# Stacking a second token group's q and k earlier, moving two weight splits, and rounding ternary weights by integer conversion

## The chip, the cores and the metric

The kernel runs as one program on all 8 NeuronCores of a Trainium2 chip, each core on its own eighth of the batch and with no exchange between cores. The metric is the time of the slowest core, in microseconds of device time; the median of the runs stands for a kernel.

## What is computed

`x` is 64 x 96 x 512 in float32. Three stages follow one another, and everything is wanted at float32 accuracy except the ternary weights, which are exactly -1, 0 or 1:

```
q, k, v = split(x, 3, axis=1)                        # 64 items, 32 channels, 512 tokens
w = softmax(einsum('bct,bcs->bts', q*s, k*s))        # 512 x 512 per item
h = einsum('bts,bcs->bct', w, v)                     # 64 x 32 x 512

y = layernorm(h)                                     # now 32 positions of width 512
q, k = rope(rmsnorm(y @ Wq.T)), rope(rmsnorm(y @ Wk.T)); v = y @ Wv.T      # 16 heads, 4 kv heads
h = h + softmax(mask(q k / sqrt(128))) v @ Wo.T

quantize(w) = clip(round(w / (mean(|w|) + eps)), -1, 1)
y = layernorm(h)
h = h + (sigmoid(y @ quantize(w1).T) * (y @ quantize(w2).T)) @ quantize(w3).T   # width 512 -> 1408 -> 512
```

## The kernel before

Each core has 8 items (M = 8), in two groups of 4 (GB = 4, NG = 2). The program is written out by hand: each engine has one list of instructions, and the engines meet only at semaphores, so the order in each list is fixed.

**Precision by parts.** A float32 operand is split into a high part (a copy rounded to the TensorE format fp32r, made by ScalarE) and a low part (raw minus high, made by VectorE or GpSimd), and products are added up over the parts. For the token attention, high and low parts of q and of k are stacked over 96 partitions in `QK[g]`, so that one matmul adds three products. Group 0 arrives from HBM already repeated three times (`thrice`, four loads of 384 KB, one per item) and is split in place: ScalarE rounds an item (L512, L514), GpSimd subtracts for items 1 and 2 (L378, L379), VectorE for item 0 and, between the maxima of item 0 and those of item 1, for item 3 (L772). Group 1 arrives once (`raw`, 512 KB, L297), is rounded by ScalarE (L516), subtracted by GpSimd (`split_low`, L330, L331), and then six SBUF to SBUF transfers of 256 KB stack the parts into `QK[1]` (`stack`, L271). PE's first matmul on group 1, `rows(4, 0)`, waits for all six (`stacked`). All six are issued by SyncE, behind the weight load `load_w(0)`.

**Token attention, per item m.** PE makes four row blocks of the scores (`rows`, L887) for VectorE to take maxima of (`maxima`, L605 to L609), PE turns the maxima (`turn_max`, L895), ScalarE puts them as two more rows of `QK` (`take_max`, L424), PE makes the four column blocks with the maxima subtracted (`cols`, L903), and ScalarE takes the exponential of each (`exps`, L428). GpSimd adds exponentials up (`sum_exps`, L341). PE runs two items ahead with `rows`. Behind the third `exps` of each item m ScalarE rounds a quarter of a weight chunk: all of chunk 0 in items 0 to 3 and all of chunk 1 in items 4 to 7 (`w_high_quarter`, L433). `weigh` (L913) and `total` (L927) multiply by v and sum.

**Between the token attention and the projections.** `finish_tokens(g)` (L616 to L621) divides on VectorE, `normalise` and `apply_norm` make `xn` (L625 to L632, with `inv_std` on GpSimd), `turn_x` (L936) transposes, `x_high` (L446, ScalarE) and `x_low` (L641, VectorE) split. `project(n, c)` (L952 to L954) takes 12 matmuls of 128 x 512 against weight chunk c in high and low parts. It waits for the low part of its chunk, which VectorE makes for chunks 0, 1, 3, 4, 5, 7, 9 (`w_low`, L670) and GpSimd for 2, 6, 8 (L350). Of the ten chunks five fit at a time (WSLOTS).

**Ternary weights.** Three matrices of 128 x 5632 per core in four chunks each. ScalarE sums absolute values (`abs_sum`, L463), PE and VectorE make 1/gamma (`invert_gamma`), ScalarE multiplies and adds 1.5 * 2^23, which rounds to a whole number (`round_`, L469), and VectorE subtracts that constant again and clips in two instructions (`clip`, L687 and L690). `up` (L1037, L1038) and `down` (L1051, L1052) are the products of the last stage.

## Time and profile before

| | before |
|---|---|
| median of 2 runs | 179.72 us (179.5 to 179.94) |
| the profiled execution's own time | 180.53 us |
| its span, slowest core (core 3) | 178.8 us |
| spans of the eight cores | 174.7 to 178.8 us |
| mean granted TensorE clock, core 3 | 0.933 |
| PE busy | 152.4 us (85%) |
| VectorE (DVE) busy | 122.0 us (68%) |
| ScalarE (ACT) busy | 111.7 us (62%) |
| GpSimd (POOL) busy | 83.8 us (47%) |
| end of the six clips in a row that stand ahead of `up` (VectorE's timeline) | 141.5 us |
| first matmul of `up`, L1037 (PE's timeline) | 144.39 us |

The span is the time from the first to the last instruction of a core; the execution's own time has 1.7 us around it. Busy shares are means over stages that differ, so they name no bound by themselves. All times of rows below are us from the start of the span of core 3, where no other core is named. A row of the timeline gives start, duration, engine, line, operation, what it writes and reads, how many instructions are merged, and in brackets the idle time before it and what ended that. "PEclk" is the granted TensorE clock as a share of 2.4 GHz.

### The profile page before, as it was taken

The numbers are of one execution on the slowest core, as the hardware profiler recorded it, in microseconds if no ns is written. First come the engines' busy times: TensorE is split into PE (matmuls) and PEld (weight loads), VectorE is DVE, ScalarE is ACT, GpSimd is POOL, SyncE is SP. The second block draws the span as 40 slices with busy tenths as digits, with TensorE's granted clock in tenths as the row PEclk, the third lists the DMA queues.
The fourth block names the chain that finished last, engine by engine and source line by source line (L and its number), as shares of the span: only waits on it lengthen the run. The fifth ranks groups of instructions, "written<-read, shape, count | busy, mean of one in ns | idle before, by whom it ended". The sixth has DMA issues, their size and how long they took to land.

```text
span 178.8 us, 2491 instructions; the slowest of 8 cores (174.7 to 178.8 us)
## 1 busy us (share of the span) xinstructions
PE 152.4 (85%) x898; PEld 106.2 (59%) x898; DVE 122.0 (68%) x200; ACT 111.7 (62%) x216; POOL 83.8 (47%) x55
## 2 busy tenths in 40 slices
PE   0408983999989999999999549999999998999992
PEld 0204532643322488788788348778878887889540
DVE  0649681686668989956499994798499646774611
ACT  2166590795777536997896385889389927547200
POOL 8069884696486995987589299000000010000000
PEclk9999998599999999999999975579978999999999
DMA  5896999920005099958475995130504400000011
GB/s 134 188 311 160 126 128 255 379 99 4 2 0 235 0 279 243 353 196 264 145 266 200 241 296 232 18 144 0 161 5 147 175 0 4 0 0 4 0 59 59
DMA packets 5788, 24.62 MB, mean 138 GB/s; under 512 B 784, under 2 KB 912, under 8 KB 4496
## 3 DMA queue, kind: packets, MB, share of 16 engines
q1 hardware_dynamic: 5776, 24.46, 47.4%
q8 instruction: 7, 0.11, 0.3%
q14 instruction: 5, 0.04, 0.1%
HBM read 22.36 MB, written 0.52 MB: 128 GB/s over the span
## 4 chain that ended last, share of the span: by engine, by line
PE 53%; issue 13%; DMA 10%; DVE 10%; POOL 6%; ACT 5%; SPq 0%; POOLq 0%; DVEq 0%
DMA qk_parts<-qk_raw 6%; PE proj L1037 5%; PE proj L1038 4%; PE proj L952 4%; DMA qk_thrice<-in_qk_thrice 4%; PE proj L954 4%; PE proj L953 4%; PE act_ring L903 4%; PE proj L983 3%; DVE scores_sb L701 3%; PE tok_den L996 3%; PE proj L887 3%; PE act_ring L1052 3%; PE act_ring L1051 3%; PE tok_den L997 3%
## 5 line engine op out<-in xcount | busy, mean ns | idle before, releaser
L605 DVE TENSOR_REDUCE tok_den<-proj 128x1 f32<-128x512 f32 x32 | 20.5, 691 | 12.0 <-PE proj L887 12.0
L887 PE MATMUL proj<-qk_parts 96*128 96x512 f32 x32 | 14.5, 550 | 15.1 <-DVE qk_parts L765 6.8
L428 ACT ACTIVATE exps<-act_ring 128x512 f32<-128x512 f32 x32 | 18.4, 596 | 13.8 <-PE act_ring L903 13.3
L345 POOL TENSOR_TENSOR rstd<-var,minus_half 128x1 f32<-128x1 f32 x4 | 4.7, 1165 | 35.2 <-DVE var L627 35.2
L1037 PE MATMUL proj<-x_hi,ternary 128*128 128x128 f16 (+1 forms) x120 | 19.8, 244 | 0.6 <-DVE x_lo L733 0.5
L952 PE MATMUL proj<-w_hi,x_hi 128*128 128x512 f32 x48 | 19.8, 412 | 0.3 <-issue 0.3
L1038 PE MATMUL proj<-x_lo,ternary 128*128 128x128 f16 (+1 forms) x120 | 19.7, 244 | 0.0
L954 PE MATMUL proj<-w_hi,x_lo 128*128 128x512 f32 x48 | 19.0, 396 | 0.0
L953 PE MATMUL proj<-w_lo,x_hi 128*128 128x512 f32 x48 | 18.9, 394 | 0.0
L887 PEld LDWEIGHTS proj<-qk_parts 96*128 96x128 f32 x32 | 8.0, 269 | 17.8 <-issue 8.3
L670 DVE TENSOR_TENSOR w_lo<-w_raw,w_hi 128x2048 fp32r<-128x2048 f32 x7 | 17.0, 2428 | 1.3 <-ACT w_hi L442 1.3
L341 POOL TENSOR_TENSOR exp_sums<-exp_sums,exps 128x512 f32<-128x512 f32 x12 | 15.3, 1275 | 5.3 <-ACT exps L428 4.4
L903 PE MATMUL act_ring<-qk_parts 98*128 98x512 f32 x32 | 16.4, 545 | 1.1 <-ACT exps L428 0.5
L469 ACT ACTIVATE ffn_raw<-ffn_raw,inv_gamma 128x1408 f32<-128x1408 f32 x12 | 17.1, 1462 | 0.0
L463 ACT ACTIVATE ternary<-ffn_raw 128x1408 f16<-128x1408 f32 x12 | 16.7, 1389 | 0.2 <-DMA ffn_raw<-in_w_ffn 0.2
L350 POOL TENSOR_TENSOR w_lo<-w_raw,w_hi 128x2048 fp32r<-128x2048 f32 x3 | 15.9, 5307 | 0.7 <-ACT w_hi L442 0.7
L455 ACT ACTIVATE squares<-proj 128x128 f32<-128x128 f32 x40 | 10.7, 302 | 8.1 <-PE proj L954 8.1
L442 ACT CAST w_hi<-w_raw 128x2048 fp32r<-128x2048 f32 x8 | 15.4, 1924 | 0.0
L359 POOL TENSOR_TENSOR roped<-rope_cos,rope_sin 128x512 f32<-128x512 f32 x8 | 12.3, 1549 | 5.5 <-DVE rope_sin L655 5.5
L903 PEld LDWEIGHTS act_ring<-qk_parts 98*128 98x128 f32 x32 | 6.9, 226 | 12.7 <-ACT exps L428 9.2
L341 POOL TENSOR_TENSOR exp_sums<-exps 128x512 f32<-128x512 f32 x8 | 11.3, 1415 | 4.8 <-ACT exps L428 4.8
L983 PE MATMUL proj<-probs_t,v 32*128 32x128 f32 x64 | 9.6, 359 | 4.2 <-DVE probs_t L713 4.2
(134 smaller groups left out, 348.2 us busy)
## 6 DMA issues: line engine op xcount, KB each, us to landing
w_raw<-in_w_attn SPq DMA_DIRECT2D x10, 1024.0 KB, 7.3
ffn_raw<-in_w_ffn SPq DMA_DIRECT2D x12, 704.0 KB, 11.1
qk_thrice<-in_qk_thrice SPq DMA_DIRECT2D x4, 384.0 KB, 8.4
qk_parts<-qk_high SPq DMA_DIRECT2D x4, 256.0 KB, 6.5
qk_raw<-in_qk SPq DMA_DIRECT2D x1, 512.0 KB, 10.9
qk_parts<-qk_raw SPq DMA_DIRECT2D x2, 256.0 KB, 10.1
v_t<-in_v_t SPq DMA_DIRECT2D x2, 256.0 KB, 10.4
out<-ffn_raw SPq DMA_DIRECT2D x2, 256.0 KB, 2.0
```

Source lines behind the costliest of these rows:

```text
L341: nc.gpsimd.tensor_tensor(SUM[m][:, :], before[:, :], exp_tile(m, i)[:, :], ALU.add).then_inc(summed, 1)
L428: nc.scalar.activation(exp_tile(m, i)[:, :], bank[:, :], ACT.Exp, scale=TOK_SCALE).then_inc(ring_read, 1)
L469: nc.scalar.activation(raw_ffn[w][:, chunk(c)], raw_ffn[w][:, chunk(c)], ACT.Copy, bias=MAGIC, scale=inv_gamma[:, w:w + 1]).then_inc(round ...
L605: ins = nc.vector.reduce_max(row_max[:, m, 2 * half + i:2 * half + i + 1], PB[2 * half + i][:, :], AX.X)
L670: nc.vector.tensor_tensor(w_lo[s][:, :], w_raw[s][:, :], w_hi[s][:, :].bitcast(FP32), ALU.subtract).then_inc(w_split[j], 1)
L887: ins = nc.tensor.matmul(PB[t][:, :], QK[g][0:PARTS, 0, b, t * P:(t + 1) * P], QK[g][0:PARTS, 1, b, :], start=True, stop=True)
L903: nc.tensor.matmul(bank[:, :], QK[g][:, 1, b, i * P:(i + 1) * P], QK[g][:, 0, b, :], start=True, stop=True).then_inc(ring_full, 1)
L952: nc.tensor.matmul(bank[:, :], xh[n][:, k, :], high, start=(k == 0), stop=False)
L953: nc.tensor.matmul(bank[:, :], xh[n][:, k, :], low, start=False, stop=False)
L954: ins = nc.tensor.matmul(bank[:, :], xl[n][:, k, :], high, start=False, stop=(k == KD - 1))
L1037: nc.tensor.matmul(dst, w, x2h[:, k, n0 * P:n1 * P], start=(k == 0), stop=False)
L1038: ins = nc.tensor.matmul(dst, w, x2l[:, k, n0 * P:n1 * P], start=False, stop=(k == KD - 1))
```

## The change

- The load of `raw` (group 1's q and k) moves to second place in SyncE's list, ahead of items 1 to 3 of group 0. ScalarE rounds it right behind item 0 and ahead of items 1 to 3. GpSimd subtracts it (`split_low`) ahead of items 1 and 2 of group 0, and waits for that subtraction to be done.
- The six stacking transfers are shared out: SyncE issues three, ScalarE issues three, two of them between its copy of `raw` and its copies of items 1 to 3, the third after these. SyncE's `load_w(0)` goes behind its three.
- Weight chunk 0 is rounded in quarters in items 4 to 7; items 0 to 3 have no quarter. Chunk 1 is rounded whole after the last item, ahead of chunk 2 and of `x_high(0)`.
- VectorE: `w_low(0)` moves from ahead of `finish_tokens(0)` to behind `apply_norm(0)`, and `w_low(1)` from there to behind `finish_tokens(1)`, ahead of `normalise(1)`.
- PE: `turn_max(0)` goes ahead of `rows(1, 0)`.
- `round_` is gone. The first `clip` instruction multiplies by 1/gamma, takes the minimum with 1 and writes int16; the second reads the int16, takes the maximum with -1 and writes float16.

```diff
+        def put(engine, third, of, src):
+            rows = slice(third * CH, (third + 1) * CH)
+            engine.dma_start(QK[1][rows, of, :, :].bitcast(FP32), src[:, of, :]).then_inc(stacked, DMA)
...
                 sp.wait_ge(qk_high, 1)
-                put(0, 0, high)
-                put(1, 0, high)
-                put(0, 1, high)
-                put(2, 1, high)
-                sp.wait_ge(q_low, 1)
-                put(2, 0, raw)
+                put(sp, 1, 0, high)
+                put(sp, 2, 1, high)
                 sp.wait_ge(k_low, 1)
-                put(1, 1, raw)
+                put(sp, 1, 1, raw)
...
             for b in range(GB):
                 sp.dma_start(thrice[:, b, :, :], thrice_in[:, b]).then_inc(thrice_loaded[b], DMA)
                 if b == 0:
+                    sp.dma_start(raw[:, :, :], qk_in).then_inc(qk_loaded, DMA)
                     sp.dma_start(ident[:, :], ident_in).then_inc(ident_loaded, DMA)
-            sp.dma_start(raw[:, :, :], qk_in).then_inc(qk_loaded, DMA)
+            stack()
             load_w(0)
-            stack()
...
+            pool.wait_ge(const_set, NG)
+            split_low()
+            pool.wait_ge(k_low, 1)
             for b in (1, 2):
                 pool.wait_ge(qk_rounded, b + 1)
...
-            split_low()
             pool.wait_ge(ones_set, 2)
...
-            def round_(w, c):
-                act.wait_ge(inv_set, w + 1)
-                nc.scalar.activation(raw_ffn[w][:, chunk(c)], raw_ffn[w][:, chunk(c)], ACT.Copy, bias=MAGIC,
-                                     scale=inv_gamma[:, w:w + 1]).then_inc(rounded, 1)
...
                     nc.scalar.copy(QK[0][0:PARTS, 0, b, :], thrice[:, b, 0, :]).then_inc(qk_rounded, 1)
+                    act.wait_ge(qk_loaded, DMA)
+                    nc.scalar.copy(high[:, :, :].bitcast(F32R), raw[:, :, :]).then_inc(qk_high, 1)
+                    act.wait_ge(qk_high, 1)
+                    put(act, 0, 0, high)
+                    put(act, 0, 1, high)
                 else:
                     nc.scalar.copy(QK[0][0:PARTS, :, b, :], thrice[:, b, :, :]).then_inc(qk_rounded, 1)
-            act.wait_ge(qk_loaded, DMA)
-            nc.scalar.copy(high[:, :, :].bitcast(F32R), raw[:, :, :]).then_inc(qk_high, 1)
+            act.wait_ge(q_low, 1)
+            put(act, 2, 0, raw)
             take_max(0)
...
-                        w_high_quarter(m // KD, m % KD)
+                        if m >= GB:
+                            w_high_quarter(0, m - GB)
                         if m + 1 < M:
                             take_max(m + 1)
+            w_high(1)
             w_high(2)
             x_high(0)
...
                 n = FFN_CHUNKS * w + c + 1
-                dve.wait_ge(rounded, n)
-                nc.vector.tensor_scalar(tern[:, w, chunk(c)], raw_ffn[w][:, chunk(c)], -MAGIC, 1.0, ALU.add, ALU.min
+                dve.wait_ge(inv_set, w + 1)
+                whole = tern[:, w, chunk(c)].bitcast(I16)
+                nc.vector.tensor_scalar(whole, raw_ffn[w][:, chunk(c)], inv_gamma[:, w:w + 1], 1.0, ALU.mult, ALU.min
                                         ).then_inc(topped, 1)
                 dve.wait_ge(topped, n)
-                nc.vector.tensor_scalar(tern[:, w, chunk(c)], tern[:, w, chunk(c)], -1.0, None, ALU.max
-                                        ).then_inc(tern_done, 1)
+                nc.vector.tensor_scalar(tern[:, w, chunk(c)], whole, -1.0, None, ALU.max).then_inc(tern_done, 1)
...
-            w_low(0)
             finish_tokens(0)
             normalise(0, h1[0][:, :], 1.0)
...
             apply_norm(0, h1[0][:, :], xn[:, :], xn_done)
-            w_low(1)
+            w_low(0)
             x_low(0)
             finish_tokens(1)
+            w_low(1)
             normalise(1, h1[1][:, :], 1.0)
...
             rows(0, 0)
             rows(0, 1)
+            turn_max(0)
             rows(1, 0)
-            turn_max(0)
             rows(1, 1)
```

The calls of `round_` in ScalarE's list, twelve roundings in all, are left out of the diff above; all are removed.

## Rows read from the trace of the kernel before

**Rows 1.** Timeline of PE, around the first matmul on group 1.
```profile
25.50 1.04 PE L903 MATMUL act_ring<-qk_parts 98*128 98x512 f32 x2 [0.22 <-ACT qk_parts L424]
29.57 1.22 PE L887 MATMUL proj<-qk_parts 96*128 96x512 f32 x2 [3.03 <-DMA qk_parts<-qk_raw]
```

**Rows 2.** Windows: length, busy PE, PEld, DVE, ACT, POOL, then PEclk, DMA share, GB/s.
```profile
17.00:29.50 12.50, 8.19 (x25) 4.27 (x24) 8.09 (x18) 7.66 (x14) 10.88 (x9) 1.00 1.05 136
29.70:36.50 6.80, 6.80 (x20) 4.04 (x21) 4.12 (x8) 4.13 (x8) 3.81 (x3) 0.51 1.05 379
...
101.00:105.00 4.00, 0.00 (x0) 0.00 (x0) 3.90 (x10) 3.87 (x5) 2.57 (x2) 0.95 1.00 272
105.00:114.00 9.00, 8.95 (x68) 7.69 (x68) 5.38 (x6) 5.45 (x8) 6.57 (x2) 0.50 0.52 189
```

**Rows 3.** Timeline of SyncE's queue: the first four stacking transfers.
```profile
14.99 2.53 SPq L271 DMA_DIRECT2D qk_parts<-qk_high  x4
```

**Rows 4.** Timeline of PE on core 1, the same first matmuls on group 1.
```profile
27.57 0.73 PE L887 MATMUL proj<-qk_parts 96*128 96x512 f32 x2 [2.50 <-DMA qk_parts<-qk_raw]
```

**Rows 5.** Timeline of ScalarE, from the first loads to x_high(0).
```profile
9.44 1.04 ACT L514 CAST qk_parts<-qk_thrice 96x1024 fp32r<-96x1024 f32 x1 [4.07 <-DMA qk_thrice<-in_qk_thrice]
...
12.47 1.05 ACT L514 CAST qk_parts<-qk_thrice 96x1024 fp32r<-96x1024 f32 x1 [0.28 <-DMA qk_thrice<-in_qk_thrice]
...
36.86 0.57 ACT L424 CAST qk_parts<-act_ring 2x512 fp32r<-2x512 f32 x1
...
56.11 1.89 ACT L442 CAST w_hi<-w_raw 128x2048 fp32r<-128x2048 f32 x1
58.43 0.59 ACT L446 CAST x_hi<-proj 128x512 fp32r<-128x512 f32 x1 [0.42 <-PE proj L936]
```

**Rows 6.** Groups by line on ScalarE, costliest first.
```profile
L428 ACT ACTIVATE exps<-act_ring 128x512 f32<-128x512 f32 x32 | 18.4, 596 | 13.8 <-PE act_ring L903 13.3
L469 ACT ACTIVATE ffn_raw<-ffn_raw,inv_gamma 128x1408 f32<-128x1408 f32 x12 | 17.1, 1462 | 0.0
```

**Rows 7.** Timeline of VectorE: item 3's split, then the weight splits.
```profile
13.55 3.17 DVE L772 TENSOR_TENSOR qk_parts<-qk_thrice,qk_parts 32x512 fp32r<-32x512 f32 x2 [2.68 <-ACT qk_parts L514]
...
47.83 2.28 DVE L670 TENSOR_TENSOR w_lo<-w_raw,w_hi 128x2048 fp32r<-128x2048 f32 x1
...
57.60 2.28 DVE L670 TENSOR_TENSOR w_lo<-w_raw,w_hi 128x2048 fp32r<-128x2048 f32 x1
...
60.40 0.70 DVE L616 STREAM_TRANSPOSE den_t<-proj 128x512 f32<-128x512 f32 x1
...
62.90 0.70 DVE L625 BATCH_NORM_STATS2 stats<-h 128x6 f32<-128x512 f32 x1
...
67.03 0.55 DVE L632 TENSOR_SCALAR xn<-h,mv,rstd 128x512 f32<-128x512 f32 x1 [0.53 <-POOL rstd L345]
...
71.66 0.68 DVE L641 TENSOR_TENSOR x_lo<-proj,x_hi 128x512 fp32r<-128x512 f32 x1
```

**Rows 8.** Timeline of GpSimd: the splits of weight chunks 2 and 6.
```profile
58.08 6.28 POOL L350 TENSOR_TENSOR w_lo<-w_raw,w_hi 128x2048 fp32r<-128x2048 f32 x1 [0.69 <-ACT w_hi L442]
...
94.02 5.07 POOL L350 TENSOR_TENSOR w_lo<-w_raw,w_hi 128x2048 fp32r<-128x2048 f32 x1
```

**Rows 9.** Timeline of PE: first matmuls of project(0, 0) and of project(1, 0).
```profile
60.58 0.47 PE L952 MATMUL proj<-w_hi,x_hi 128*128 128x512 f32 x1 [0.33 <-issue]
...
72.44 0.47 PE L952 MATMUL proj<-w_hi,x_hi 128*128 128x512 f32 x1
```

**Rows 10.** Windows, the last stage; columns as in rows 2.
```profile
151.00:170.00 19.00, 18.89 (x187) 15.28 (x186) 12.28 (x19) 9.23 (x14) 0.00 (x0) 1.00 0.01 2
```

**Rows 11.** Groups by line on VectorE, from 100 us on: the clips.
```profile
L687 DVE TENSOR_SCALAR ternary<-ffn_raw 128x1408 f16<-128x1408 f32 x12 | 10.6, 884 | 1.6 <-ACT ffn_raw L469 1.6
L690 DVE TENSOR_SCALAR ternary<-ternary 128x1408 f16<-128x1408 f16 x12 | 6.3, 527 | 0.4
```

**Rows 12.** Timeline of VectorE: the scaling of the first scores.
```profile
94.65 4.99 DVE L701 TENSOR_TENSOR scores_sb<-scores_sb,rms_inv 128x512 f32<-128x512 f32 x1
```

More of the change, by code:

```diff
@@ L22 @@
 F16 = mybir.dt.float16
+I16 = mybir.dt.int16
 ALU = mybir.AluOpType
@@ L61 @@
 NBANKS = 4
-MAGIC = 1.5 * 2.0 ** 23
 GATES = ((0, 4, 0, 1), (4, 5, 0, 2), (5, 7, 0, 2), (7, 9, 0, 2), (9, 11, 0, 2), (0, 4, 1, 2))
@@ L220, in program @@
         x2n_done, x2h_done = sem("x2n_done"), sem("x2h_done")
-        abs_summed, inv_set, rounded, topped, tern_done = (sem("abs_summed"), sem("inv_set"), sem("rounded"),
-                                                           sem("topped"), sem("tern_done"))
+        abs_summed, inv_set, topped, tern_done = sem("abs_summed"), sem("inv_set"), sem("topped"), sem("tern_done")
         gate_full, tanhed, gated, hid_hi, hid_lo = sem("gate_full"), sem("tanhed"), sem("gated"), sem("hid_hi"), sem("hid_lo")
@@ L267, in stack @@
             def stack():
-                def put(third, of, src):
-                    rows = slice(third * CH, (third + 1) * CH)
-                    sp.dma_start(QK[1][rows, of, :, :].bitcast(FP32), src[:, of, :]).then_inc(stacked, DMA)
                 sp.wait_ge(qk_high, 1)
-                put(0, 0, high)
-                put(1, 0, high)
-                put(0, 1, high)
-                put(2, 1, high)
-                sp.wait_ge(q_low, 1)
-                put(2, 0, raw)
+                put(sp, 1, 0, high)
+                put(sp, 2, 1, high)
                 sp.wait_ge(k_low, 1)
-                put(1, 1, raw)
+                put(sp, 1, 1, raw)
             def load_w(j):
@@ L557, in _ @@
             take_turned(1, 3)
-            round_(0, 0)
             w_high(8)
@@ L565, in _ @@
             w_high(9)
-            round_(0, 1)
-            round_(0, 2)
-            round_(0, 3)
             abs_sum(1, 0)
@@ L576, in _ @@
             for c in range(FFN_CHUNKS):
-                round_(1, c)
-            for c in range(FFN_CHUNKS):
                 abs_sum(2, c)
@@ L581, in _ @@
             x2_high(1)
-            round_(2, 0)
             hidden_high(0)
-            round_(2, 1)
             for s in range(1, len(GATES)):
@@ L587, in _ @@
                 hidden_high(s)
-                if s in (1, 4):
-                    round_(2, 2 + s // 4)
         @block.vector
```

## The prediction, made before the changed kernel ran

> **What bounds the kernel now.** I read the spans and clocks of the cores first: all eight run the same course within 4.1 us, and core 3 is the slowest at 178.8 us. Busy shares come next, and they mislead here: PE is busy 85% of the span, but its order of work meets a few waits, and what a stage is worth depends on the wait that ends last in it. So I went through the timelines engine by engine, in three stretches.
>
> The first is the token attention. PE makes its last column block of group 0 that it can make ahead at 25.50, is done at 26.54, and then sits until 29.57 for the stacked parts of group 1 [rows 1]. The reader should see two things. The stacking is not only late, it is slow: SyncE issues the first four transfers from 14.99 on [rows 3], and between 17.0 and 29.5 the DMA engines are fully busy at 136 GB/s, where they move 379 GB/s in the next stretch [rows 2]. And the wait costs more than its 3.03 us: from 29.7 to 36.5 the granted clock is 0.51 of 2.4 GHz, which is its lower level, and the pair of row blocks takes 1.22 us [rows 1, 2]. On core 1, whose wait was 2.50 us, the same pair took 0.73 us [rows 4].
>
> The second stretch is the start of the projections, 60.58 to 72.44 and beyond [rows 9]. Here PE runs without a gap, because the weight splits were made in time: chunk 0's low part at 47.83, while VectorE waited for sums anyway, and chunk 1's at 57.60, while ScalarE rounded x [rows 7]. The third is the last stage, where PE is busy 18.89 of 19.0 us [rows 10]: nothing that ScalarE or VectorE saves there shortens it.
>
> **The change, part by part.** First the start. `raw` arrives second. The second load of before arrived at 9.44 [rows 5]; this one is a third larger, so I take 9.8. ScalarE then spends 1.04 on it (it has a few more partitions and as many columns as an L514 copy), 2 x 0.63 = 1.3 on issuing two transfers (2.53 us for four on SyncE, rows 3), and 3 x 1.05 on items 1 to 3: item 3 is rounded at 9.8 + 1.0 + 1.3 + 3.1 = 15.2, where before it was at 12.47 + 1.05 = 13.5 [rows 3, 5]. Behind that rounding stands VectorE's split of item 3, and behind that the maxima of item 1, so group 0 starts 1.7 us later [rows 7]. GpSimd puts two subtractions of `raw` ahead of items 1 and 2; PE's `rows(1, 0)` waits for them, but not longer than VectorE does, so this is covered by the 1.7. `turn_max(0)` ahead of `rows(1, 0)` only moves ScalarE's input earlier, and ScalarE is at its copies: nothing. The quarters taken out of items 0 to 3 stood ahead of `take_max` and are worth about 0.3 us before PE comes to group 1. PE would then reach it at 26.5 + 1.7 - 0.3 = 27.9.
>
> Are the stacked parts there? ScalarE's and SyncE's first transfers are issued at about 11, and the first bytes followed 2 us behind the issue before (14.99 to 17.0). The six took from 17.0 to 29.5, 12.5 us, at full DMA share [rows 2]. By this row they end at about 13 + 12.5 = 25.5, two queues or one. That is 2.4 us ahead of PE, so the wait goes. The weight load and the v loads now stand behind them and are needed later than 30.
>
> On the queues the Trainium skill says (DMA: Bandwidth & Descriptors, Issuing engines are not separate DMA queues) that DMAs of several engines run on the same 16 DMA engines and that only issue time is saved. The saturated share in rows 2 agrees; a doubled rate would give about 19 instead of 25.5, and the sum would be the same, because PE comes at 27.9 either way.
>
> What is gained by the time of `take_max(4)`: before, it ran 7.3 us behind PE's resumption (29.57 to 36.86) [rows 1, 5]. At the upper clock and without a quarter, ScalarE sets the pace: five exponentials and one more `take_max` at 0.60 each are 3.6, and the first column block and the turning of item 3's maxima, 1.2, come ahead [rows 6]. So 27.9 + 4.8 = 32.7 instead of 36.9: **-4.2**. Bounds: if PE stays at the lower level the 7.3 remain, 27.9 + 7.3 = 35.2, or -1.7; if items 1 to 3 arrive so that only 1 us is lost, -4.8. From item 4 on the list is as before (quarter included), so the gain is carried to the end of the attention.
>
> Then the projections, in times of the trace of before. ScalarE now has two 1.89 copies from 56.2 on, chunk 1's ahead of chunk 2's, so `x_high(0)` begins at 60.0 and not at 58.43 [rows 5]. VectorE's `w_low(0)` lies beside it (57.7 to 60.0), for nothing. `x_low(0)` ends at 60.0 + 0.6 + 0.7 = 61.3, and project(0, 0) starts there, not at 60.58 [rows 9]: +0.8. Its 12 matmuls took 2.8 us, so PE is through at 64.2. Chunk 1's low part is late next: `finish_tokens(1)` comes first, 60.40 to 62.86 before, 2.5 us [rows 7], so it can start at 63.8. But GpSimd's split of chunk 2 now starts at 60.0, and these two do not run side by side: GpSimd's took 6.28 us from 58.08, and VectorE's from 57.60 held it up until 59.88, which leaves 4.5 of its own [rows 7, 8]. It ends at 64.6, VectorE's at 66.9. So project(0, 1) starts at 67.0 and PE waits 2.8 us; before, it started at 60.58 + 2.8 = 63.4. **+3.6.** Nothing makes this good: `normalise(1)` stands behind the split, `xn(1)` comes at 70.7 instead of 67.03 and `x_low(1)` ends at 76.1 instead of 72.34, where project(1, 0) started at 72.44 [rows 7, 9]. That is **+3.7** by VectorE's list, the same amount by another way. Bounds: without the wait for GpSimd and without ScalarE's 1.5, the 2.3 us of one split alone; with 0.8 more, 4.5.
>
> The Trainium skill has the same for the two engines (SBUF, Who interferes with whom): a VectorE instruction with two SBUF inputs and a GpSimd instruction reading SBUF hold a shared port in turn. By it the wait is whole, as in the sum.
>
> The new wait of 2.8 us is about as long as the one removed (3.03), so the clock can fall again: core 3 and its 3.03 paid, core 1 and its 2.50 did not [rows 1, 2, 4]. At the lower level for 6.8 us PE loses up to 3.4; VectorE's lateness covers 0.4 of it, leaving 3.0. If the stretch begins inside the wait, less. I take **+2.0**, between 0 and 3.0.
>
> The integer rounding takes 12 x 1.46 = 17.1 us from ScalarE [rows 6], none of it on the path: PE is full in the last stage [rows 10], and until then ScalarE waits for PE. The two clip instructions cost 0.88 and 0.53 [rows 11]. No row has an int16 tile; the nearest is float16, of the same width, so I take 0.53 again and with it 0 for the edit. Bound above: at the 1.33 ns per element of the 0.68 us `x_low` over 512 [rows 7] the second instruction takes 1.87, 1.3 more for each of the six clips that end at 141.5; they would end at 149.5, and `up`, which waits for them, started at 144.39 (both in the table): 5.1. Below nothing: no gain, since nobody waits for a clip before.
>
> **The sum:** 178.8 - 4.2 + 3.7 + 2.0 = 180.3 us of span, 182.0 with the 1.7 around it; the profiled execution stands 0.8 above the median of its runs, so **181.2 us**, against 179.72.
>
> **Rivals.**
> - *The clock holds through the new wait*: 181.2 - 2.0 = **179.2**. For it: core 1. Against: the wait is 0.3 longer, and ahead of it PE has just 2.8 us of matmuls behind another pause of 1 us. Chance 0.22.
> - *Faster: the port order at the first scores turns round.* VectorE's scaling took 4.99 us at 94.65 because GpSimd's split of chunk 6, begun at 94.02, held the port; an instruction of that shape takes 0.68 [rows 7, 8, 12]. PE stood from 101 to 105, and then ran 9 us at the lower level [rows 2]. If GpSimd comes 0.63 us later against VectorE, 4.3 us go, and of the 9 us a third if the clock then holds (an estimate between none and half): 181.2 - 7.3 = **173.9**. It decides from a shift of 0.63 us. Against: both hang on the same rope of project(1, 3), so they shift together, and nothing of the change lies between them. Chance 0.10.
> - *Slower: the stacking is late after all.* The transfers that ScalarE issues go on a second queue beside the loads of items 2 and 3. If those come 2.4 us later or the stacking does, PE waits again at group 1 and keeps the lower level: the gain falls from 4.2 to 0 or so, **185.4**. For it: the DMA engines are full. Against: 2.4 us of room. Chance 0.14.
> - *Slower: int16 runs element by element.* The bound above: 181.2 + 5.1 = **186.3**. For it: no row has the type. Against: the float16 clip of the same width took 0.53. Chance 0.06.
>
> The forecast itself has 0.48, and its own range, by the bounds of its terms, is 179.5 to 184.
>
> **How the numbers follow.** About 2% (3.6 us) is what a measurement of this kernel tells from no change: 176.1 and 183.3 are the edges. Faster: the port case, 0.10, and 0.02 of the clock case. Slower: the two slower cases except a fifth, 0.16, and 0.08 of the forecast's upper end, 0.24. The rest, 0.64, is within 2%. The range runs from 177.4, where the clock case with the larger first gain ends, to 184.6; it leaves out the port case and most of the late stacking.
>
> **What would show it.** Right, step by step: the first `rows` on group 1 follow their predecessor at about 27.9 with no wait for a DMA; rates there at the upper level, and `take_max(4)` at 32 to 33; `x_high(0)` behind two 1.9 us copies; a gap on PE of 2 to 3.5 us between the first 12 matmuls of L952 to L954 and the next, ended by VectorE's split; the granted clock at its lower level behind it; clips of 0.9 and 0.5. Wrong: a DMA wait ahead of group 1; no gap behind the first projection; a gap at 101 that is gone; an int16 clip over 1 us.

## The result and the profile after

| | before | after |
|---|---|---|
| median | 179.74 us (17 runs, 178.67 to 180.73) | 182.1 us (18 runs, 179.72 to 183.69) |
| profiled execution, its span on core 3 | 180.53, 178.8 us | 181.72, 179.9 us |
| spans of the cores | 174.7 to 178.8 us | 177.4 to 179.9 us |
| ScalarE, GpSimd busy | 111.7, 83.8 us | 95.2, 78.7 us |

The ratio of comparable runs is 1.0094, 95% interval 1.0065 to 1.0123: 1.7 us slower, measurable, and within the 2% called the same. The forecast was 181.2.

Comparisons leave out executions with a die at a lower clock or more than 1.5% above their kernel's fastest (the kernel after then has a median of 181.6 us), and as that leaves none of the kernel before on the chip of e5 to e8 (184.5 us and more), these four have no ratio and stand against the 179.7 us that it has elsewhere. The kernel after spreads more widely than the kernel before: by the medians of the table the difference is 2.4 us and not 1.7, still within the 2%.

Line numbers are those of the kernel after: `rows` is L878, `cols` L894, `take_max` L422, the projections L943 to L945, `turn_x` L927, VectorE's weight split L660, GpSimd's L346, the stacking transfers L265.

The first stretch. Timeline of PE, core 3, around the first matmul on group 1, answering to [rows 1]:

```profile
27.67 0.50 PE L894 MATMUL act_ring<-qk_parts 98*128 98x512 f32 x1
28.55 0.73 PE L878 MATMUL proj<-qk_parts 96*128 96x512 f32 x2 [0.39 <-DMA qk_parts<-qk_raw]
```

The 3.03 us wait is 0.39 us, and the pair of row blocks takes 0.73 and not 1.22: the clock stays at its upper level. Timeline of ScalarE, answering to [rows 5]:

```profile
8.83 1.04 ACT L507 CAST qk_high<-qk_raw 128x1024 fp32r<-128x1024 f32 x1 [2.89 <-DMA qk_raw<-in_qk]
...
14.75 1.04 ACT L512 CAST qk_parts<-qk_thrice 96x1024 fp32r<-96x1024 f32 x1 [1.39 <-DMA qk_thrice<-in_qk_thrice]
15.82 0.57 ACT L422 CAST qk_parts<-act_ring 2x512 fp32r<-2x512 f32 x1
...
33.60 0.57 ACT L422 CAST qk_parts<-act_ring 2x512 fp32r<-2x512 f32 x1 [0.33 <-PE act_ring L886]
...
52.88 3.69 ACT L440 CAST w_hi<-w_raw 128x2048 fp32r<-128x2048 f32 x2
56.47 0.58 ACT L444 CAST x_hi<-proj 128x512 fp32r<-128x512 f32 x1
```

`take_max(4)` runs at 33.60, 3.3 us earlier than at 36.86. But the row at 52.88 is new: two whole weight copies in a row stand ahead of `x_high(0)`. The stack itself arrived late; chain of waits, core 3:

```profile
14.75 0.01 ACT qk_parts L512
14.76 13.75 DMA qk_parts<-qk_raw
28.51 0.04 issue
28.55 0.73 PE proj L878 x2
```

ScalarE's third transfer, issued at 14.76, took 13.75 us to land.

The second stretch. Timeline of PE, core 3, L943 alone, which is the first of the three matmuls of each step; shown are steps of the first three projections, four steps in each, answering to [rows 9]:

```profile
57.88 0.47 PE L943 MATMUL proj<-w_hi,x_hi 128*128 128x512 f32 x1 [0.86 <-DVE x_lo L631]
...
60.05 0.39 PE L943 MATMUL proj<-w_hi,x_hi 128*128 128x512 f32 x1
63.45 0.50 PE L943 MATMUL proj<-w_hi,x_hi 128*128 128x512 f32 x1 [2.56 <-DVE w_lo L660]
64.25 0.39 PE L943 MATMUL proj<-w_hi,x_hi 128*128 128x512 f32 x1
65.10 0.63 PE L943 MATMUL proj<-w_hi,x_hi 128*128 128x512 f32 x1
66.38 0.63 PE L943 MATMUL proj<-w_hi,x_hi 128*128 128x512 f32 x1
67.66 0.63 PE L943 MATMUL proj<-w_hi,x_hi 128*128 128x512 f32 x1
68.60 0.39 PE L943 MATMUL proj<-w_hi,x_hi 128*128 128x512 f32 x1
```

PE runs out of split weights after the first projection and waits 2.56 us. Behind it two steps (65.10 to 66.38 to 67.66) are 1.28 us apart, where those of the first projection are 0.70 apart: the lower clock, as the windows of PE on core 3 (columns as in [rows 2]) say:

```profile
62.00:65.00 3.00, 1.55 (x6) 1.33 (x7) 2.93 (x5) 0.07 (x1) 0.51 (x1) 0.96 1.01 172
65.00:68.00 3.00, 3.00 (x8) 2.32 (x8) 2.48 (x3) 0.10 (x1) 2.02 (x1) 0.50 1.00 287
68.00:71.00 3.00, 3.00 (x15) 2.36 (x14) 2.37 (x7) 1.14 (x9) 1.98 (x2) 0.97 1.02 327
```

Why the split is late stands in VectorE's timeline and, in the second fence, GpSimd's, answering to [rows 7, 8]:

```profile
57.09 0.69 DVE L631 TENSOR_TENSOR x_lo<-proj,x_hi 128x512 fp32r<-128x512 f32 x1 [0.44 <-ACT x_hi L444]
57.69 0.71 DVE L606 STREAM_TRANSPOSE den_t<-proj 128x512 f32<-128x512 f32 x1
...
60.19 3.21 DVE L660 TENSOR_TENSOR w_lo<-w_raw,w_hi 128x2048 fp32r<-128x2048 f32 x1
```

```profile
56.65 4.61 POOL L346 TENSOR_TENSOR w_lo<-w_raw,w_hi 128x2048 fp32r<-128x2048 f32 x1 [2.48 <-ACT w_hi L440]
```

Chunk 1's split stands behind the second `finish_tokens`, begins at 60.19 and ends 3.21 later instead of 2.28, because GpSimd's split runs until 61.26.

The rest. The scaling of the first scores is as slow as in [rows 12], and the clips, last two rows, take 0.94 and 0.53 (groups by line of VectorE) where [rows 11] has 0.88 and 0.53:

```profile
96.32 4.99 DVE L692 TENSOR_TENSOR scores_sb<-scores_sb,rms_inv 128x512 f32<-128x512 f32 x1
```

```profile
L679 DVE TENSOR_SCALAR ternary<-ffn_raw,inv_gamma 128x1408 int16<-128x1408 f32 x12 | 11.3, 943 | 0.0
L682 DVE TENSOR_SCALAR ternary<-ternary 128x1408 f16<-128x1408 int16 x12 | 6.3, 527 | 0.4
```

**Where the time went.** One core misleads when others differ by 4 us, so I took six points from the timelines of all eight cores and wrote down the median over the cores (us):

| kernel | `take_max(0)` | `take_max(4)` | first projection | `turn_x(1)` | first `weigh_values` | end of PE |
|---|---|---|---|---|---|---|
| before | 14.32 | 35.62 | 59.60 | 68.06 | 104.12 | 173.55 |
| after | 15.81 | 33.11 | 57.38 | 69.70 | 105.75 | 175.12 |
| e1 | 14.10 | 35.37 | 59.09 | 67.53 | 103.60 | 172.82 |
| e2 | 13.95 | 35.05 | 59.62 | 71.60 | 107.65 | 177.25 |
| e3 | 15.50 | 32.44 | 56.36 | 64.82 | 100.87 | 170.47 |
| e4 | 15.44 | 33.05 | 57.31 | 68.59 | 104.64 | 174.16 |
| e5 | 15.26 | 32.36 | 56.62 | 68.84 | 100.69 | 170.81 |
| e7 | 15.23 | 33.02 | 57.25 | 70.07 | 106.11 | 175.50 |
| e8 | 15.54 | 32.95 | 56.91 | 65.36 | 97.19 | 167.69 |
| e9 | 15.50 | 32.79 | 56.70 | 65.17 | 96.99 | 166.74 |

After against before: 2.2 us gained up to the first projection, 3.9 lost between it and `turn_x(1)` (12.32 instead of 8.46), nothing behind it (36.05 and 36.06, then 69.37 and 69.43). That is +1.6 at the end of PE, and +1.7 was measured.

### The profile page after: what moved, and what is told of

Read it like the earlier page. It is cut to its first block, busy times and chain, and to the rows that moved or that the text cites. A ratio compares the mean times of both kernels' runs of the same rounds, so it can differ in the third digit from the quotient of the medians.

```text
span 179.9 us, 2479 instructions; the slowest of 8 cores (177.4 to 179.9 us)
## 1 busy us (share of the span) xinstructions
PE 150.8 (84%) x898; PEld 105.4 (59%) x898; DVE 122.7 (68%) x200; ACT 95.2 (53%) x201; POOL 78.7 (44%) x55
## 4 chain that ended last, share of the span: by engine, by line
PE 50%; DMA 14%; DVE 14%; issue 12%; ACT 7%; SPq 1%; POOLq 0%; POOL 0%; DVEq 0%
DMA qk_parts<-qk_raw 8%; DMA qk_thrice<-in_qk_thrice 6%; PE proj L1028 4%; PE proj L1029 4%; PE proj L943 4%; PE proj L945 4%; PE proj L944 4%; PE act_ring L894 4%; PE proj L974 3%; ACT w_hi L440 3%; DVE scores_sb L692 3%; PE tok_den L987 3%; PE act_ring L1043 3%; PE act_ring L1042 3%; PE tok_den L988 2%
## 5 line engine op out<-in xcount | busy, mean ns | idle before, releaser
L943 PE MATMUL proj<-w_hi,x_hi 128*128 128x512 f32 x48 | 20.6, 428 | 3.4 <-DVE w_lo L660 2.6
L878 PE MATMUL proj<-qk_parts 96*128 96x512 f32 x32 | 12.8, 500 | 12.4 <-DMA ident<-in_identity 9.4
L945 PE MATMUL proj<-w_hi,x_lo 128*128 128x512 f32 x48 | 19.6, 409 | 0.0
L944 PE MATMUL proj<-w_lo,x_hi 128*128 128x512 f32 x48 | 19.4, 405 | 0.0
L660 DVE TENSOR_TENSOR w_lo<-w_raw,w_hi 128x2048 fp32r<-128x2048 f32 x7 | 17.3, 2470 | 1.3 <-ACT w_hi L440 1.3
L440 ACT CAST w_hi<-w_raw 128x2048 fp32r<-128x2048 f32 x9 | 17.2, 1923 | 0.0
L878 PEld LDWEIGHTS proj<-qk_parts 96*128 96x128 f32 x32 | 7.2, 239 | 14.8 <-DMA ident<-in_identity 9.4
L894 PE MATMUL act_ring<-qk_parts 98*128 98x512 f32 x32 | 14.8, 491 | 1.0 <-ACT exps L426 0.7
L346 POOL TENSOR_TENSOR w_lo<-w_raw,w_hi 128x2048 fp32r<-128x2048 f32 x3 | 14.2, 4747 | 2.5 <-ACT w_hi L440 2.5
L355 POOL TENSOR_TENSOR roped<-rope_cos,rope_sin 128x512 f32<-128x512 f32 x8 | 10.3, 1294 | 9.1 <-DVE rope_sin L645 9.1
L943 PEld LDWEIGHTS proj<-w_hi,x_hi 128*128 128x128 f32 x48 | 9.4, 196 | 6.9 <-DVE w_lo L660 3.0
L894 PEld LDWEIGHTS act_ring<-qk_parts 98*128 98x128 f32 x32 | 6.5, 208 | 11.7 <-ACT exps L426 8.8
L1028 PEld LDWEIGHTS proj<-x_hi,ternary 128*128 128x128 f16 x120 | 11.7, 98 | 1.7 <-DVE x_lo L724 0.7
## 6 DMA issues: line engine op xcount, KB each, us to landing
v_t<-in_v_t SPq DMA_DIRECT2D x2, 256.0 KB, 15.2
```

The source lines that it names most:

```text
L440: nc.scalar.copy(w_hi[s][:, :], w_raw[s][:, :]).then_inc(w_high_done, 1)
L660: nc.vector.tensor_tensor(w_lo[s][:, :], w_raw[s][:, :], w_hi[s][:, :].bitcast(FP32), ALU.subtract).then_inc(w_split[j], 1)
L878: ins = nc.tensor.matmul(PB[t][:, :], QK[g][0:PARTS, 0, b, t * P:(t + 1) * P], QK[g][0:PARTS, 1, b, :], start=True, stop=True)
L894: nc.tensor.matmul(bank[:, :], QK[g][:, 1, b, i * P:(i + 1) * P], QK[g][:, 0, b, :], start=True, stop=True).then_inc(ring_full, 1)
L943: nc.tensor.matmul(bank[:, :], xh[n][:, k, :], high, start=(k == 0), stop=False)
L944: nc.tensor.matmul(bank[:, :], xh[n][:, k, :], low, start=False, stop=False)
```

## The experiments

My theory is the prediction's: an early second group is worth about 3 us, the late weight splits cost a wait and a fallen clock, and the integer rounding does nothing. The rival is that the early group itself gives its gain back later. Four runs on that (e1 to e4), then three on what makes the stack late (e6, e7, e10) and three on the stall at the first scores (e5, e8, e9). No run makes the early group quite alone: e3 has the integer rounding too, which e1 puts at nothing, and its quarters stand in new places.

**e1, the integer rounding alone**, on the kernel before: `round_` out, the two clips of the change in.

```diff
-                dve.wait_ge(rounded, n)
-                nc.vector.tensor_scalar(tern[:, w, chunk(c)], raw_ffn[w][:, chunk(c)], -MAGIC, 1.0, ALU.add, ALU.min
+                dve.wait_ge(inv_set, w + 1)
+                whole = tern[:, w, chunk(c)].bitcast(I16)
+                nc.vector.tensor_scalar(whole, raw_ffn[w][:, chunk(c)], inv_gamma[:, w:w + 1], 1.0, ALU.mult, ALU.min
```

> The kernel before with the integer rounding alone: ScalarE's twelve roundings (1.46 us each, 17.1 us together) go and VectorE's two clip instructions round and clip through int16. Theory A (the prediction's): nothing on the path changes, TensorE is full in the last stage and the first clips wait for nobody; 179.7 us, ratio 1.00 within 0.003, the int16 clips 0.9 and 0.5 us. Theory B (int16 runs element by element): the second instruction takes about 1.9 us instead of 0.53 and the first up-projection starts up to 5 us later; 181 to 185 us. Theory C (ScalarE's roundings did hold something up): faster by 1 us or more.

Ratio 0.9983, interval 0.9953 to 1.0012. Clips 944 and 527 ns. Theory A: 17.1 us of ScalarE's work are worth at most 0.5% here, and nothing that can be told from zero.

**e2, the moved weight splits alone**, on the kernel before.

```diff
-                        w_high_quarter(m // KD, m % KD)
+                        if m >= GB:
+                            w_high_quarter(0, m - GB)
...
+            w_high(1)
             w_high(2)
...
-            w_low(0)
             finish_tokens(0)
...
-            w_low(1)
+            w_low(0)
             x_low(0)
             finish_tokens(1)
+            w_low(1)
```

> The kernel before with the moved weight splits alone: chunk 0's high part in quarters of items 4 to 7, chunk 1's behind the attention, VectorE's low parts behind the first normalisation and behind the second finish. Theory A: TensorE waits about 2.6 us (2.56 in the changed kernel) between the first and the second projection, its clock falls behind that wait for some us, and project(1, 0) begins 3.7 to 5 us later than before against the end of the attention; 183.4 to 184.7 us, and with it the early start of group 1 must be worth -3.2 us by itself. Theory B (what is lost in the changed kernel is lost by the early group or by the integer rounding, and this order is neutral): 179.7 us, no wait above 1 us between the first projections.

184.4 us, ratio 1.0274, interval 1.0237 to 1.0310. Timeline of PE on core 2 (here the projection is L954):

```profile
60.06 0.47 PE L954 MATMUL proj<-w_hi,x_hi 128*128 128x512 f32 x1 [0.86 <-DVE x_lo L643]
...
65.63 0.50 PE L954 MATMUL proj<-w_hi,x_hi 128*128 128x512 f32 x1 [2.54 <-DVE w_lo L672]
66.44 0.63 PE L954 MATMUL proj<-w_hi,x_hi 128*128 128x512 f32 x1
67.72 0.63 PE L954 MATMUL proj<-w_hi,x_hi 128*128 128x512 f32 x1
```

The same wait and the same fallen clock come without the early group. By the table `take_max(4)` to the first projection is 0.6 us longer than before (the two copies ahead of `x_high(0)`), the first projection to `turn_x(1)` 3.5, `take_max(0)` is 0.4 earlier, and the other stretches are within 0.2. That makes 3.7 at the end of PE. The whole lost 4.9, as the slowest core counts: core 0 stays at the lower clock from about 65 to 71.5 and takes 14.1 us from the first projection to `turn_x(1)`, where the other seven take 11.3 or 12.8. Theory A, and the rival is out for this part. The run moves ScalarE's and VectorE's work together; which of the two alone would make the wait is not tested.

**e3, the early group with the weights split in time**, on the kernel after: all eight quarters in items 4 to 7, two in each, and VectorE's splits where they stood before.

```diff
-                        if m >= GB:
-                            w_high_quarter(0, m - GB)
+                    if m >= GB and i in (0, 2):
+                        done = 2 * (m - GB) + i // 2
+                        w_high_quarter(done // KD, done % KD)
...
-            w_high(1)
             w_high(2)
...
+            w_low(0)
             finish_tokens(0)
...
             apply_norm(0, h1[0][:, :], xn[:, :], xn_done)
-            w_low(0)
+            w_low(1)
             x_low(0)
             finish_tokens(1)
-            w_low(1)
```

> The changed kernel, but with both weight chunks split in time again: ScalarE makes two quarters in each of items 4 to 7 (chunk 0 in items 4 and 5, chunk 1 in items 6 and 7, each quarter 0.61 us; it waits 0.8 to 2.1 us in each of items 5 to 7 for TensorE), none behind the attention; VectorE's low part of chunk 0 stands ahead of the first finish, where it waited 3.60 us for TensorE, and chunk 1's behind apply_norm(0). Theory A (the two effects are separate): the 3.2 us of the early group stay and the wait of 2.56 us ahead of the second projection and the fallen clock go; 176.0 to 177.0 us, ratio to before 0.98 to 0.985. Theory B (what the early group gains is given back later in any case, by waits on transfers, GpSimd or the rope): 179 to 181 us. Item 4 may take 0.6 us longer, since ScalarE is without slack there.

177.8 us, ratio 0.9902, interval 0.9871 to 0.9932: faster than both kernels, though against before by less than 2%. The first projection is reached without a wait for data, and the stretch to `turn_x(1)` is back at 8.46. PE on core 3, first matmul of the first and of the second projection, 2.87 us apart, which is the first one's own length:

```profile
56.03 0.47 PE L943 MATMUL proj<-w_hi,x_hi 128*128 128x512 f32 x1 [0.34 <-issue]
...
58.90 0.39 PE L943 MATMUL proj<-w_hi,x_hi 128*128 128x512 f32 x1
```

The gain of 3.2 us at the first projection is still 3.1 at the end of PE, so the rival is out here too. The time itself missed the expected 176 to 177 by 0.8. The cores are spread wider: most spans are 172.6 to 175.6, but core 2 needs 176.9, and the slowest core counts. Its matmuls keep a slow pace until 35 us; PE on core 2, where on core 3 the same pair took 0.62 to 0.66 from 23.5 on:

```profile
32.93 1.05 PE L878 MATMUL proj<-qk_parts 96*128 96x512 f32 x2
35.47 0.63 PE L878 MATMUL proj<-qk_parts 96*128 96x512 f32 x2
```

The granted clock's row reads 1.00 there. All cores of all kernels begin at this pace; in the kernel after the last of them has left it by 27.4 us, and core 6 of the kernel before left it only at 37. What sets that pace I did not test.

**e4, idle matmuls in the wait**, on the kernel after. They add ten matmuls whose result nobody reads.

```diff
             project(0, 0)
+            scrap = enter("turn", 0, 0)
+            for _ in range(10):
+                nc.tensor.matmul(scrap[:, :], xh[0][:, 0, :], w_hi[0][:, 0:512], start=True, stop=True)
             project(0, 1)
```

> The changed kernel with ten idle matmuls of 128x512 on TensorE between the first and the second projection, written to a bank whose next use starts anew: TensorE is busy through the wait for VectorE's low part (2.56 us), and the wait for the weights is as long as ever. Theory A (the pause also costs clock): the granted clock keeps its upper level there, matmuls behind stay at 0.23 us apart instead of 0.43, and project(1, 0) starts about 1.3 us earlier; 180.4 us, against about 181.7 for the changed kernel. Theory B (the late split alone costs, VectorE's list is the pace whatever TensorE's clock): no change against the changed kernel, 181.7 us.

PE on core 3 (L1084 is the filler):

```profile
58.95 2.49 PE L1084 MATMUL act_ring<-w_hi,x_hi 128*128 128x512 f32 x10
61.66 0.50 PE L943 MATMUL proj<-w_hi,x_hi 128*128 128x512 f32 x1 [0.22 <-DVE w_lo L660]
...
67.37 0.60 PE L927 MATMUL proj<-ident,xn 128*128 128x128 f32 x4
```

From the second projection to `turn_x(1)` it is 5.71 us, and 7.25 in the kernel after on this core. So the fallen clock cost 1.54 us and the wait 2.8. In the kernel after all eight cores wait 2.53 to 2.56; from the first projection to `turn_x(1)` three of them (0, 1, 5) take 11.2 us and five 12.8; here all eight take 11.3. The median of the comparable runs is 180.8, against 181.6 of the kernel after (ratio to before 1.0081, interval 1.0042 to 1.0120), and by the two intervals against before that 0.8 is not separate. The traces decide for theory A: with TensorE kept busy no core has the 12.8 us any more, and in the median over the cores `turn_x(1)` comes 1.1 us earlier than in the kernel after.

**e5, one line of GpSimd's list**, on the kernel after.

```diff
             add_rope(1, 3)
-            w_low(6)
             add_rope(1, 4)
+            w_low(6)
             inv_rms_q(1)
             w_low(8)
```

> The changed kernel with one line moved: GpSimd's split of weight chunk 6 (5.08 us from 95.68) stands behind its last rope instead of ahead of it. It tests the price that the prediction's rival of the port order put on that stall. Theory A (VectorE's scaling of the first scores, 4.99 us at 96.32 where the same shape takes 0.69 later, is held up by that split, and TensorE's pause of 4.16 us and its 9 us at the lower clock hang on it): the scaling takes 0.7 us, the pause shrinks by 4 us or goes, the clock keeps its upper level; 174.5 to 177.7 us, 4 to 7 less than the changed kernel. Theory B (the pause is only moved, since output(0) now waits for the split of chunk 6): 180 to 182 us.

The four comparable runs: 176.9, 177.0, 178.5 and 178.7 us, so 177.8 in the middle, about 3.8 less than the kernel after has on other chips. VectorE on core 6, then GpSimd, then PE:

```profile
97.46 0.69 DVE L692 TENSOR_TENSOR scores_sb<-scores_sb,rms_inv 128x512 f32<-128x512 f32 x1
```

```profile
102.21 4.99 POOL L346 TENSOR_TENSOR w_lo<-w_raw,w_hi 128x2048 fp32r<-128x2048 f32 x1
107.17 5.49 POOL L367 TENSOR_TENSOR rms_inv<-mean_sq,minus_half 128x16 f32<-128x16 f32 x1
112.09 4.87 POOL L346 TENSOR_TENSOR w_lo<-w_raw,w_hi 128x2048 fp32r<-128x2048 f32 x1
```

```profile
117.01 0.79 PE L987 MATMUL tok_den<-w_hi,ctx_hi 128*128 128x512 f32 x1 [4.50 <-POOL w_lo L346]
```

The scaling takes 0.69 instead of 4.99, PE's pause of 4.16 us ahead of the first `weigh_values` goes, and that matmul comes 4.2 us earlier (31.85 instead of 36.05 behind `turn_x(1)`). Then another pause of 4.50 us stands where none was: the output projection now comes before GpSimd's split of chunk 8 is done, which stands behind the rms. Both theories have a part: the 4.2 are real, and what more was expected, from the clock, was lost again at the next wait: behind it the same matmuls take 0.63 us where they took 0.40 ahead of it. The Trainium skill (SBUF — State Buffer, Who interferes with whom) says that a VectorE instruction with two SBUF inputs and a GpSimd instruction reading SBUF exclude each other, and that the one issued first holds the shared port for its whole length. The rows agree: GpSimd's split began at 95.68 and the scaling at 96.32 in the kernel after, 0.64 later.

**e6, all six transfers on SyncE's queue**, on the kernel after.

```diff
-                    put(act, 0, 0, high)
-                    put(act, 0, 1, high)
...
-            put(act, 2, 0, raw)
...
+                put(sp, 0, 0, high)
                 put(sp, 1, 0, high)
+                put(sp, 0, 1, high)
                 put(sp, 2, 1, high)
+                sp.wait_ge(q_low, 1)
+                put(sp, 2, 0, raw)
```

> The changed kernel with all six stacking transfers issued by SyncE, ahead of the first weight load, and none by ScalarE. Theory A (the order in the queue decides: in the changed kernel ScalarE's third transfer, issued at 14.76 and landed at 28.5, shares the DMA engines with the 1 MB of weights that SyncE issued behind its own): the six land at 26 to 27.5, ScalarE has 1.5 us more room, so items 1 to 3 are rounded earlier, and group 1 is reached without a wait; 180.5 to 181.5 us. Theory B (two queues are needed, issue time decides): the six land at 29.5 or later and TensorE waits 1 us and more at group 1 on all cores; 182.5 to 185 us.

**e7, the loads behind the stack held back**, on the kernel after.

```diff
             stack()
+            sp.wait_ge(stacked, 6 * DMA)
             load_w(0)
```

> The changed kernel with SyncE waiting until all six stacked parts have landed before it issues the first weight load and what follows. Theory A (the loads behind take DMA bandwidth from the stacking): the parts land at about 26 instead of 28.5, no core waits at group 1 (0.28, 0.39 and 1.04 us on three cores of the changed kernel), TensorE's times ahead of it do not change; 181.2 to 181.7 us, 0.4 less at most. Theory B (the stacking is bounded by its own 2 KB rows into 32 partitions): the parts land at 28 to 28.5 as before, and the v loads come 3 us later, which nobody notices before about 38; no change.

These two are read from the traces; e7 has one comparable time, 181.2 us, and e6 none (184.5 to 186.2 us), so whether one queue is faster in the whole stays open. SyncE on core 6 of e7 could issue the weight load, and so had all six parts, at 23.85:

```profile
12.60 0.55 SPq L265 DMA_DIRECT2D qk_parts<-qk_raw x1
23.85 0.35 SPq L283 DMA_DIRECT2D w_raw<-in_w_attn x1
```

Windows on the same core: the DMA engines are idle from 22 on (columns as in [rows 2]; DMA share and GB/s last).

```profile
17.00:22.00 5.00, 3.06 (x9) 1.49 (x8) 4.90 (x9) 1.16 (x3) 2.64 (x2) 1.00 0.98 130
22.00:25.50 3.50, 3.50 (x11) 2.46 (x10) 2.16 (x4) 2.51 (x5) 2.54 (x2) 1.00 0.05 12
```

In e6, core 3, the issues and, for all transfers into `qk_parts`, the time from issue to landing (from the view of that tile):

```profile
L265 SPq DMA_DIRECT2D qk_parts<-qk_high x4: 578/592/639, 9.3 to 11.3; - x4
L265 SPq DMA_DIRECT2D qk_parts<-qk_raw x2: 586/590/594, 11.9 to 12.5; - x2
DMA to landing us min/median/max: 5.7/7.1/8.9
```

The last was issued at 12.5 and none took more than 8.9, so they had landed by about 21.5. Core 3 is the best of e6. Over its eight cores the last of the six lands at 21.5 to 25.5, in e7 at 19.4 to 24.2, and in the kernel after at 25.4 to 29.7. No core of either run waited at group 1. Theory A holds in both, and more strongly than I had it: without the loads beside it the stack is through at 24.2 on the latest core, and it was the company of SyncE's loads that made it 28.5. e7 has two queues as well, so it is not the second queue's speed but its place: ScalarE's third transfer was issued at 14.76, when SyncE had put 1 MB of weights and 0.5 MB of v behind its own three, and the two queues were served side by side. The Trainium skill says how that is shared (DMA: Bandwidth & Descriptors, Queues, rings and completion order): each DMA engine takes packets in turn from the queue rows that have work. The 13.75 us of that transfer on core 3, against at most 8.9 in one queue on the same core, agree with it; on the other cores of e6 the longest took 9.2 to 12.7.

**e8, e3 and e5 together.**

> The kernel with the early second group and both weight chunks split in time, with GpSimd's split of chunk 6 behind its last rope as well. Theory A (the three effects are separate and add): 177.8 us less 4 to 7, that is 171 to 174 us, ratio to before 0.95 to 0.97. Theory B: the pause is only moved, 176.5 to 178.5 us.

Three comparable runs, 174.2, 174.4 and 176.1 us: just above theory A's 171 to 174 and below theory B's 176.5 to 178.5. End of PE 167.69, 5.9 less than before: 2.7 from the stretch up to the first projection, 4.2 from the scores, 1.1 given back later. The same new wait, PE on core 3:

```profile
111.67 0.79 PE L987 MATMUL tok_den<-w_hi,ctx_hi 128*128 128x512 f32 x1 [4.49 <-POOL w_lo L346]
```

and VectorE beside GpSimd's split, which began at 106.76: the second clip takes 4.70 where it had 0.53.

```profile
107.30 4.70 DVE L682 TENSOR_SCALAR ternary<-ternary 128x1408 f16<-128x1408 int16 x1
```

**e9, chunk 8 ahead of the rms** in GpSimd's list, on e8 (`w_low(8)` and `inv_rms_q(1)` change places).

> The kernel of e8 with GpSimd's split of chunk 8 ahead of the second group's rms instead of behind it: in e8 TensorE waited 4.49 us in the first output projection for that split, which ran from 106.76. Theory A (the split is just late by its place): it runs from 101.8 and ends at 106.5 to 107, where TensorE needs it at 107; the 4.5 us go and 169.5 to 171 us are left, against 174.3 for e8. Theory B (VectorE and GpSimd share more than they can do there, and the next split or VectorE's context parts, 0.69 us each without a neighbour, are late instead): 172.5 to 174.5 us.

PE on core 3:

```profile
107.14 0.50 PE L987 MATMUL tok_den<-w_hi,ctx_hi 128*128 128x512 f32 x1 [1.37 <-POOL w_lo L346]
110.66 0.50 PE L987 MATMUL tok_den<-w_hi,ctx_hi 128*128 128x512 f32 x1 [1.42 <-DVE w_lo L660]
117.33 0.93 PE L974 MATMUL proj<-probs_t,v 32*128 32x128 f32 x7 [0.87 <-DVE probs_t L704]
```

One wait of 4.49 became three of 3.66 together. 175.3 us (three comparable runs, 174.0 to 175.5), ratio to before 0.9722, interval 0.9657 to 0.9786. The middle time is above the range of either theory; the rows speak for theory B. VectorE is held up beside GpSimd in both kernels (its split of chunk 7 takes 5.89 us here and 5.88 in e8, a clip then 2.90 and 4.70), and once chunk 8 is ready, VectorE's own split of chunk 9 is what the output projection waits for next. e9 is the fastest kernel with an interval against before; from e8, which ran on another chip, it can't be told apart.

**e10, e9 with one queue for the stack.**

> The kernel of e9 with all six stacking transfers on SyncE's queue, ahead of the weights. Theory A (in one queue the six are moved before the loads behind them): the DMA engines are through with them by 22, where with two queues the last of them lands at 28.5; ScalarE, which issues none, rounds item 3 some 0.5 us earlier; no core waits at group 1. TensorE came there with a wait of 1.0 us at most, so the time is 0 to 1 us lower than e9's. Theory B (the second queue is what makes the stack early): the parts land at 29.5 or later and all cores wait for them, 1 to 3 us slower than e9.

Its single comparable time is 173.2 us. No core waits at group 1, where on two cores of e9 the wait was 0.87 and 1.09 and on one of them (core 7) the lower clock followed. The last of the six lands at 22.2 to 26.2 over the cores, 24.9 to 30.5 in e9. That agrees with theory A, though 22 was too early; for the time it is thin ground, one run.

## Why the prediction held, and where it missed

- **Start 1.7 us later.** `take_max(0)` came 1.5 us later over the cores, 0.5 on core 3, and PE was ready for group 1 1.7 us later over the cores and at 28.16 on core 3, for the 27.9 of the sum. So the size was right, but not the reason: I had item 3's rounding end at 15.2 because of ScalarE's own work; it ended at 15.79, and ScalarE had stood idle for DMA twice, 1.50 and 1.39 us, while items 1 to 3 arrived. The profile showed one thing that I had not listed: `ident` now stands behind `raw`, and PE's first matmul waited for it until 9.36. It cost nothing: VectorE was done with item 0's maxima and waited 2.33 us for item 3's rounding.
- **"By this row they end at about 13 + 12.5 = 25.5, two queues or one."** This step failed, and in both directions. Undisturbed, the stack ends earlier, at 22.9 on core 3 and at 19.4 to 24.2 over the cores (e7), mostly because it starts earlier: the first two transfers were issued at 9.3 there, 9.9 in the kernel after, and not at 11. Its length was about right (13.6 us from the first issue to the last landing on core 3, 14.5 in the kernel before). And two queues are not like one: beside the loads it ended at 28.5. The wait that I had at nothing was 0.39 us on core 3, and at most 1.04 (core 5). The term was saved by the 2.4 us of room that the sum had. The rival of the late stack named the right danger and wanted the clock to fall as well; it did not, at waits of 0.28 to 1.04 us. That was luck in part: behind waits of 1.09 us (e9, core 7) and 1.17 us (e4, core 7) it did fall.
- **-4.2 by `take_max(4)`.** -3.3 on core 3, -2.5 over the cores. The mechanism was right, the term was mis-sized: PE's readiness 0.3 us late, the 0.39 us of wait and 5.05 us from group 1 to `take_max(4)` instead of 4.8 make core 3's difference, and the other cores of before had waited less than core 3's 3.03 (1.47 to 2.93), so they had less to win.
- **+0.8 for `x_high(0)` behind two copies.** +0.6 (3.3 gained at `take_max(4)`, 2.7 at the first projection, core 3).
- **+3.6 (in the sum +3.7) at the second projection: that 0.8 and a wait of 2.8 us for chunk 1's low part.** The wait is 2.56, ended by VectorE's split, which was 0.93 us slower beside GpSimd's. From the first projection to `turn_x(1)` the wait costs 2.8 (e4). Right.
- **+2.0 for the clock.** 1.54 on five cores, none on three (e4). Right in kind; but the reason that I gave, that 3.03 us paid and 2.50 did not, rests on a misread row. On core 1 of the kernel before only the first pair behind the wait took 0.73 us; the clock fell right behind it, as its windows say (columns as in [rows 2]):

```profile
28.50:31.50 3.00, 3.00 (x10) 1.89 (x9) 1.56 (x3) 2.27 (x4) 1.64 (x2) 0.50 1.06 421
```

Waits of 1.93, 1.97 and 1.98 us (cores 4, 5 and 2) had a granted clock of 0.50 behind them too, and in the kernel after equal waits of 2.53 to 2.56 us had both outcomes. So the length of the wait does not sort the cores, and the rival in which the clock holds had no support from core 1. The clock did hold on three cores of eight, but not for that reason.
- **The integer rounding at 0.** e1: 0.9983, not separate from 1. The rival of int16 element by element is out: 0.53 us.
- **The rival of the port order** did not come, as the two engines did shift together: the scaling took 4.99 again. But its price, 7.3 us, was wrong. Made by one moved line (e5), the turn gives about 3.8, since the sum did not ask what the output projection would meet when it came 4 us earlier.

The sum was +1.5 at the span; measured on core 3 +1.1, over the cores +1.6 at the end of PE. That it came so near is partly luck, for its errors went against each other. On core 3 the first term was 0.9 us too large, the clock term 0.5 and the copies' term 0.2 too large, which gives the 1.7 measured at `turn_x(1)`; 0.5 of these were gone again at the end of PE, and what took them back stays open. Over the cores the first term was 1.7 too large, and the loss between the first projection and `turn_x(1)` was 3.9 where I had 4.8.

## What to carry to other kernels

Work moved off a stretch where it hid can cost its length and, behind the new gap, what the clock does: here 0.6 us copies and 2.3 us splits that ran in others' waits were worth 4.9 us (e2) once TensorE had to wait for them, more than the removed wait of 3 us gave back (3.2 at the first projection, e3). When a stall is removed, list what the next stage waits for at its earlier time, before counting the gain. And let a transfer that others wait for go first in one queue, or hold back the bulk loads; a second queue did not protect it here (28.5 us against 21.5 and 22.9 on core 3). What that is worth in the whole was at most the waits, 1 us and less, and no run separates it.

## What the runs showed of the hardware

- The stack of six 256 KB transfers from SBUF to SBUF moves at 130 GB/s with a DMA share of 0.98 (e7, 17 to 22 us), where loads from HBM moved 396 GB/s at 1.05 in the kernel after (28.5 to 33).
- A VectorE instruction with one input can also be held up by GpSimd's split: the clip of 0.53 us took 4.70 in e8, until GpSimd's split had ended (111.62).
- The same wait of 2.5 us before the same matmuls was followed by the lower granted clock on five cores and not on three; with ten idle matmuls in the wait (e4) on none.
- VectorE wrote int16 from float32 in 943 ns for 1408 columns (float16 in 884, with another pair of operations) and read it again in 527, as fast as float16.
- TensorE ran at a slower pace while the granted clock's record read 1.00: pairs of 96x512 took 1.05 us on core 2 of e3 until 35 us, and 0.63 behind that.
